# Attention over a token's heads as TensorE products of block-diagonal keys and values

### Which function is being tuned?

```
q = x @ Wq + bq
kv_latent = x @ Wdown + bdown
kv = kv_latent @ Wup + bup
q = q.reshape(B, T, H, Dh)
kv = kv.reshape(B, T, H, 2 * Dh)
k, v = jnp.split(kv, 2, axis=-1)
q = apply_rope(q)
k = apply_rope(k)
att = jnp.einsum('bthd,btgd->bthg', q, k) / jnp.sqrt(jnp.float32(Dh))
att = jax.nn.softmax(att, axis=-1)
out = jnp.einsum('bthg,btgd->bthd', att, v)
out = out.reshape(B, T, D)
return out @ Wout + bout
```

### What does the change do?

The attention over heads is computed by TensorE. Queries, keys and values are projected with features on the partitions, 512 tokens at once; in place of swapping halves for the rotary step, each of queries and keys is projected a second time with swapped weight columns, VectorE multiplies both with tables and GpSimd adds them. Rotated queries and keys and the values are stored to DRAM. From there each chunk is loaded in 24 DMAs so that eight tokens stand on 128 partitions: the queries side by side, the keys and values as a block-diagonal matrix, whose zeros are set once. One product of 32 columns of queries with 128 columns of keys then gives the scores of eight tokens, and likewise for the values after a transpose of the exponentials; four such products stand in four column quarters of the array. The results are divided by the row sums, transposed back, stored to DRAM in eight DMAs, loaded with features on the partitions and projected out. The block tiles of queries, keys and values exist once; most others twice. Projections run two chunks ahead of the attention and the output projection one behind, so there are eleven iterations. The rotary tables are first transposed, stored to DRAM and loaded again by chunk. The stage's loops over chunks are unrolled.

```diff
--- before.py
+++ after.py
@@ -1555,322 +1555,597 @@
...
+PROJECTED = ("latent", "k0", "k0_partner", "k1", "k1_partner", "q0", "q0_partner", "q1", "q1_partner",
+             "v0", "v1")
+ROTATED = ("k0", "k1", "q0", "q1")
...
+def attention_over_heads(nc, sem, tag, x, x_out, ident, weights, rotary, scratch):
...
+        def by_dim(t, n, i):
+            s0 = n * CHUNK + i * GROUPS
+            return t.rearrange("(h d) s -> d h s", d=HD)[:, :, s0:s0 + GROUPS]
...
+            def store_angles():
+                sp.wait_ge(angles_copied, 2)
+                for i in range(2):
+                    for g in range(P // HD):
+                        sp.dma_start(table_dram[i].rearrange("d (j g s) -> g d j s", j=TPC, s=P)[g],
+                                     cos_sin_t[g * HD:(g + 1) * HD, i]).then_inc(angles_stored, DMA)
+                sp.wait_ge(angles_stored, 2 * P // HD * DMA)
+            def load_tables(n):
+                if n >= 2:
+                    sp.wait_ge(read["dve"], count["q1_partner", n - 2][1])
+                for i in range(2):
+                    for h in range(P // HD):
+                        sp.dma_start(table[h * HD:(h + 1) * HD, n % 2, i, :], table_dram[i][:, n * CHUNK:(n + 1) * CHUNK]
+                                     ).then_inc(table_loaded[n % 2], DMA)
...
+            def store_rotated(n, r):
+                done = 4 * n + r
+                m = r % 2
+                sp.wait_ge(rotation_made, done + 1)
+                sp.dma_start((k_dram, q_dram)[r // 2][m * P:(m + 1) * P, n * CHUNK:(n + 1) * CHUNK],
+                             rotated[:, done % 2, :]).then_inc(rotation_stored[done % 2], DMA)
+            def load_queries_keys(n):
+                for b in range(2):
+                    sp.wait_ge(rotation_stored[b], (n + 1) * 2 * DMA)
+                if n:
+                    sp.wait_ge(scores_ready, n * BLOCKS)
+                for i in range(TOKENS):
+                    rows = slice(i * HD, (i + 1) * HD)
+                    sp.dma_start(q_block[rows, 0:H, :], by_dim(q_dram, n, i)).then_inc(qk_loaded[n % 2], DMA)
+                    sp.dma_start(k_block[rows, i, :, :], by_dim(k_dram, n, i)).then_inc(qk_loaded[n % 2], DMA)
+            def load_values(n):
+                sp.wait_ge(values_stored[n % 2], (n // 2 + 1) * 2 * DMA)
+                if n:
+                    sp.wait_ge(result_ready, n * BLOCKS)
+                for i in range(TOKENS):
+                    s0 = n * CHUNK + i * GROUPS
+                    sp.dma_start(v_block[i * H:(i + 1) * H, i, :, :],
+                                 v_dram.rearrange("(g d) s -> g d s", d=HD)[:, :, s0:s0 + GROUPS]
+                                 ).then_inc(values_loaded[n % 2], DMA)
...
+            load_raw(0)
+            load_angles()
+            load_weights()
+            load_raw(1)
+            store_angles()
+            load_tables(0)
+            load_tables(1)
+            sp.wait_ge(constants_set, 4)
+            for it in range(-2, CHUNKS + 1):
+                if 0 <= it - 1:
+                    load_results(it - 1)
+                if 0 <= it < CHUNKS:
+                    load_residual(it)
+                if it + 2 < CHUNKS:
+                    for r in range(4):
+                        store_rotated(it + 2, r)
+                if 0 <= it + 1 < CHUNKS:
+                    load_queries_keys(it + 1)
+                    load_values(it + 1)
+                if 2 <= it + 4 < CHUNKS:
+                    load_raw(it + 4)
+                if 2 <= it + 3 < CHUNKS:
+                    load_tables(it + 3)
+                if 0 <= it - 1:
+                    store_y(it - 1)
...
+            def add_rotated(n, r):
+                done = 4 * n + r
+                b = done % 2
+                pool.wait_ge(read["dve"], count[ROTATED[r] + "_partner", n][1])
+                if done >= 2:
+                    pool.wait_ge(rotation_stored[b], done // 2 * DMA)
+                pool.tensor_tensor(rotated[:, b], rot_a[:, b], rot_b[:, b], ALU.add).then_inc(rotation_made, 1)
...
+            def fill(what, n):
+                here = place[what, n]
+                for unit, at in place.items():
+                    if at == here - 2:
+                        reader, reads = count[unit]
+                        pe.wait_ge(read[reader], reads)
+                return unit_ps[:, here % 2, :]
...
+            def scores_of(n, b):
+                at = n * BLOCKS + b
+                if b == 0:
+                    pe.wait_ge(qk_loaded[n % 2], (n // 2 + 1) * 2 * CHANGED)
+                if at >= 2:
+                    pe.wait_ge(shifted, at - 1)
+                for i in range(4):
+                    for j in range(4):
+                        group = j * QUADS + b * 4 + i
+                        done = pe.matmul(score_ps[32 * j:32 * j + 32, at % 2, i * P:(i + 1) * P], q_block[:, :, group],
+                                         k_block[:, :, :, group].rearrange("p t g -> p (t g)"), start=True, stop=True,
+                                         tile_position=(0, 32 * j))
+                done.then_inc(scores_ready, 1)
+            def results_of(n, b):
+                at = n * BLOCKS + b
+                if b == 0:
+                    pe.wait_ge(values_loaded[n % 2], (n // 2 + 1) * CHANGED)
+                pe.wait_ge(turn_copied, n * len(TURNS) + TURNS.index(("e", b)) + 1)
+                if at:
+                    pe.wait_ge(result_read, at)
+                for i in range(4):
+                    for j in range(4):
+                        group = j * QUADS + b * 4 + i
+                        done = pe.matmul(result_ps[32 * j:32 * j + 32, i * P:(i + 1) * P],
+                                         exps_t[:, at % 2, i * P + 32 * j:i * P + 32 * j + 32],
+                                         v_block[:, :, :, group].rearrange("p t d -> p (t d)"), start=True, stop=True,
+                                         tile_position=(0, 32 * j))
+                done.then_inc(result_ready, 1)
+            def turn(n, of, b):
+                at, turns = n * BLOCKS + b, n * len(TURNS) + TURNS.index((of, b))
+                if of == "e":
+                    pe.wait_ge(exp_made, at + 1)
+                else:
+                    pe.wait_ge(result_read, at + 1)
+                if turns:
+                    pe.wait_ge(turn_copied, turns)
+                for i in range(4):
+                    done = pe.transpose(turned_ps[:, i * P:(i + 1) * P], (exps if of == "e" else attended)[:, at % 2, i * P:(i + 1) * P],
+                                        ident[:, :])
+                done.then_inc(turn_ready, 1)
...
+            pe.wait_ge(angles_loaded, 2 * DMA)
...
+            for it in range(-2, CHUNKS + 1):
+                ahead, here, behind = it + 2, it, it - 1
+                projects, attends = ahead < CHUNKS, 0 <= here < CHUNKS
+                if attends:
+                    scores_of(here, 0)
+                if projects:
+                    pe.wait_ge(front.xt_ready, chunk(ahead).past(DK, DK))
+                    project("latent", ahead)
+                if attends:
+                    scores_of(here, 1)
+                if attends:
+                    turn(here, "e", 0)
+                if projects:
+                    pe.wait_ge(read["act"], count["latent", ahead][1])
+                    project("k0", ahead)
+                    project("k0_partner", ahead)
+                if attends:
+                    scores_of(here, 2)
+                    results_of(here, 0)
+                    turn(here, "e", 1)
+                if projects:
+                    project("k1", ahead)
+                    project("k1_partner", ahead)
+                if attends:
+                    scores_of(here, 3)
+                    results_of(here, 1)
+                    turn(here, "e", 2)
+                if projects:
+                    project("q0", ahead)
+                if attends:
+                    turn(here, "o", 0)
+                if projects:
+                    project("q0_partner", ahead)
+                if attends:
+                    results_of(here, 2)
+                    turn(here, "e", 3)
+                if projects:
+                    project("q1", ahead)
+                if attends:
+                    turn(here, "o", 1)
+                if projects:
+                    project("q1_partner", ahead)
+                if attends:
+                    results_of(here, 3)
+                if projects:
+                    project("v0", ahead)
+                if attends:
+                    turn(here, "o", 2)
+                if projects:
+                    project("v1", ahead)
+                if behind >= 0:
+                    project_out(behind, 0)
+                if attends:
+                    turn(here, "o", 3)
+                if behind >= 0:
+                    project_out(behind, 1)
...
+            def store_results(n):
```

(233 more changed lines are left out.)

268 lines of the change are left out of this document (105 added, 163 removed).

### What does the profiler show before the change?

One profiled execution on the slowest core, in us unless ns is written; L12 is line 12 of the kernel. 1 busy time (PEld: TensorE's weight loads), 2 busy tenths in 40 slices (PEclk: granted clock), 3 DMA queues, 4 the chain that ended last, 5 costly groups with the idle time before them and its releaser, 6 DMA issues. The chain is left out here.

```text
span 6337.9 us, 169186 instructions
## 1 busy us (share of the span) xinstructions
PE 5662.7 (89%) x63492; PEld 3385.3 (53%) x63492; DVE 4182.0 (66%) x6934; ACT 2696.5 (43%) x5424; POOL 1260.9 (20%) x681
## 2 busy tenths in 40 slices
PE   7599999999995986999999999969888989688789
PEld 3245555555553652555555555446554555466655
DVE  5688898888853236888898888332345622899822
ACT  1047776777771221676776777702221111000011
POOL 1497900000000111000000000001221000677700
PEclk9789999999997996899999999979999999777799
DMA  5412201001003133101001010031101110100010
GB/s 175 139 50 79 76 29 33 25 27 33 19 6 121 33 102 102 31 19 33 29 22 33 19 33 19 5 113 37 37 13 58 37 48 27 35 20 20 10 45 27
DMA packets 216611, 288.34 MB, mean 45 GB/s; under 512 B 17186, under 2 KB 188196, under 8 KB 207140
## 3 DMA queue, kind: packets, MB, share of 16 engines
q1 hardware_dynamic: 198180, 246.14, 12.5%
q0 software_dynamic: 4064, 25.18, 1.2%
q10 hardware_dynamic: 13600, 6.56, 0.4%
HBM read 183.19 MB, written 94.11 MB: 44 GB/s over the span
## 5 line engine op out<-in xcount | busy, mean ns | idle before, releaser
L357 DVE TENSOR_REDUCE a_piece_max<-a_first_ps 128x1 f32<-128x512 f32 (+3 forms) x4608 | 2643.4, 639 | 490.1 <-PE a_first_ps L240 457.4
L329 ACT ACTIVATE a_exps<-a_second_ps 128x512 f32<-128x512 f32 (+3 forms) x4608 | 2242.3, 566 | 1109.5 <-PE a_second_ps L240 1105.8
L240 PE MATMUL a_first_ps<-a_k_rows,a_q_rows 96*32 96x512 bf16 (+3 forms) x18432 | 2063.2, 379 | 140.4 <-DMA a_v_cols<-v_cols 99.0
L240 PE MATMUL a_second_ps<-a_q_rows,a_k_rows 98*32 98x512 bf16 (+3 forms) x18432 | 1893.9, 365 | 36.1 <-ACT a_exps L329 26.4
L276 PE MATMUL a_acc_ps<-a_exps,a_v_cols 128*32 128x512 f32 (+3 forms) x9216 | 1244.9, 561 | 1.5 <-issue 1.0
L240 PEld LDWEIGHTS a_first_ps<-a_k_rows,a_q_rows 96*32 96x32 bf16 x18432 | 683.0, 96 | 783.3 <-DVE a_piece_max L357 401.2
L240 PEld LDWEIGHTS a_second_ps<-a_q_rows,a_k_rows 98*32 98x32 bf16 x18432 | 735.0, 97 | 597.6 <-ACT a_exps L329 272.7
L894 POOL MEMSET m_spread<- 16x256 f32 x2 | 0.6, 302 | 2814.4 <-POOLq L1966 2814.4
L1040 PE MATMUL f_up_ps<-f_xt,f_wi 128*128 128x512 f32 x896 | 408.5, 599 | 6.6 <-DMA f_bias_out<-in_L_ffn_down_bias_dram 6.6
L276 PEld LDWEIGHTS a_acc_ps<-a_exps,a_v_cols 128*32 128x32 f32 x9216 | 357.5, 110 | 97.4 <-ACT a_exps L329 4.5
L1051 PE MATMUL f_y_ps<-f_wd,f_act_t 128*128 128x256 f32 x1792 | 392.1, 379 | 0.0
(11 more groups left out here) (216 smaller groups left out, 5471.8 us busy)
## 6 DMA issues: line engine op xcount, KB each, us to landing
v_cols<-p_v_tiles SPq DMA_DIRECT2D x16, 1024.0 KB, 6.9
a_v_cols<-v_cols SPq DMA_DIRECT2D x32, 512.0 KB
f_raw<-x SPq DMA_DIRECT2D x32, 512.0 KB, 4.6
q_parts<-p_parts SPq DMA_DIRECT2D x32, 384.0 KB, 2.7
k_parts<-p_parts SPq DMA_DIRECT2D x32, 384.0 KB, 2.7
a_q_rows<-q_parts SPq DMA_DIRECT2D x32, 384.0 KB
a_k_rows<-k_parts SPq DMA_DIRECT2D x32, 384.0 KB
x<-f_y SPq DMA_DIRECT2D x24, 512.0 KB, 3.2
```

What stands on the lines that cost most here:

```text
L240: done = pe.matmul(out[c:c + 32], left[:, c:c + 32], right, start=start, stop=stop, tile_position=(0, c))
L329: nc.scalar.activation(exps[:, t % NE, start:BANK], second_ps[:, t % NS, start:BANK], ACT.Exp, scale=HD ** -0.5).then_inc(exp_ready, 1)
L357: nc.vector.reduce_max(piece_max[:, qt, piece:piece + 1], first_ps[:, j % FS, 0:width], AX.X).then_inc(first_read, 1)
```

### How fast was the old version?

| | before |
|---|---|
| time, median of 3 (lowest to highest) | 6332.41 us (6327.78 to 6339.79) |
| the profiled execution's own time, and its span | 6339.66 us, 6337.9 us |
| mean granted TensorE clock over the span | 0.925 |
| the touched stage: its first load to the next stage's first load | 5385.57 to 6064.79 us |
| stretch 5385.60 to 6050.00: PE, DVE, ACT, POOL busy | 505.43, 578.41, 45.28, 472.37 us |
| the same stretch: granted clock, DMA share | 0.75, 0.07 |
| one chunk, 5608.80 to 5688.90: PE, DVE, ACT, POOL busy | 64.12, 72.10, 5.46, 58.75 us |

### What was expected?

VectorE bounds the old stage; after the change TensorE's 50 us plus 6 of open loads make 56 per iteration. Eight are 448, less 30, plus 90 start and 22 drain: stage 530, kernel 6185 us, range 6090 to 6290.

### Did it help?

Faster: a run takes 3.3% less time than it did.

The changed kernel takes 6121.52 us (median of 4 runs, 6120.13 to 6136.93); the kernel before took 6335.38 us on the same occasions. The ratio is 0.9667, with a 95% interval of 0.9655 to 0.9679: about 214 us less.

A forecast was written before the change was run, and what follows sets the result against it.

The forecast's parts named there:

- VectorE is the bound, with 26.4 us in the division: Touched stage before: VectorE busy 72 of 80 us per chunk, 26.4 in dividing probabilities, which the change removes.
- TensorE needs 42 to 72 us per chunk, say 50: Changed stage: projections 15 us, transposes 12, output projection 4, block products 10 to 40; 50 taken.
- The transposes: TensorE in the changed stage: 80 instructions at 0.155 us, 12 us per chunk.
- The block products: TensorE in the changed stage: 256 instructions per chunk, 40 us if none overlap, 10 if all four quarters do.
- the way to a slower kernel that the prediction named: No block-product overlap, loads open: 72 plus 12 us per chunk, stage 754, time about 6407; chance of slower 0.13.
- The loads of queries and keys leave 6 us open: 16 loads per chunk, 6 to 8 us plus landing, start late; mostly hidden behind TensorE's projections, 6 us open.
- DMA needs 13 us per chunk: Changed stage: about 8,200 packets of 256 bytes at 26 ns, 13 us.
- The last two: Last two of the eight counted iterations project nothing: 30 us less; the drain after them was put at 22.
- The start: Loading weights, the tables' way through DRAM and the two filling iterations: about 90 us.
- the predicted stage of 530: Touched stage after the change: 530 us in place of 679, 149 less.

### Why was the prediction right, and where its sizes were off?

The prediction said 6185 us, between 6090 and 6290: VectorE bounds the stage, the change takes the score sums and the division off it, and TensorE takes over at about 56 us per chunk of 512 tokens in place of 80. The measured time is 6121.52 us, ratio 0.9667 (0.9655 to 0.9679). Direction and range were right. The saving was sized at 149 us and is 214.

**The main cause.** In the kernel before, each tile of 128 tokens had a GpSimd product of 128x4096 that ran for 8.8 us. VectorE's division of the probabilities, which reads two tiles of SBUF, did not end before it: in all 30 tiles where the two met it ended 0.27 to 0.29 us after the product, 6608 ns on average in one chunk, where the two divisions without a product beside them took 0.42 us. With GpSimd's product cut to a sixteenth and all else left as it was, the division took 425 ns, a chunk 50.0 us in place of 80.1 (49.8 in the changed kernel), and the kernel before 6100.26 us. That is 0.9629 (0.9613 to 0.9645) of its time, a little more than the change itself gains. By that run the product's cost accounts for all that the change gains. The change makes the scores on TensorE instead: GpSimd is busy for 8.7 us of 49.8 in place of 58.8 of 80.1, and VectorE's division reads one input from PSUM and takes 0.65 us for 512 columns.

The Trainium skill states the rule on its page "SBUF — State Buffer", section "Who interferes with whom": a VectorE instruction with two SBUF inputs contends with a GpSimd instruction that reads SBUF, and whichever is issued first keeps the port for the whole instruction. The trace agrees: the divisions end 0.27 to 0.29 us after the product, while beside the same product an addition with one input in PSUM took 0.42 us and a sum 0.41.

The product cost time in two ways, and the runs separate them only in part. The division gives back 24.7 us of VectorE per chunk, and VectorE's wait for TensorE's output projection another 5.4 (5.8 us before, 0.45 with the short product, at a granted clock of 1.00 in place of 0.76). But with the product at full length GpSimd alone would still need its 58.8 us per chunk. By that estimate at most 21 of the 30.1 us could come from the division's wait alone, and the rest needs the shorter product.

**"VectorE is the bound, with 26.4 us in the division."** Right as a reading of busy time; wrong as to what the 26.4 us were. They were counted as work that goes. Since they went either way, the forecast did not suffer. But the prediction did not see that GpSimd's product was behind them. With that product cut to a sixteenth, and VectorE and TensorE still doing all their elementwise work and sums, the kernel took 6100.26 us. That kernel leaves out score terms that the result needs; a correct kernel that only shortens the product was not run.

**"TensorE needs 42 to 72 us per chunk, say 50."** It needs 40.5, just below the bottom. The transposes were counted as 80 instructions and 12 us; a float32 transpose is one MATMUL in the trace, not two like a product, and 40 instructions take about 6.2 us. The block products, given 10 to 40 us, take 16.0: products in four column quarters do run side by side. With the same products issued quarter by quarter a block of 32 instructions took 4.93 us in place of 2.07 and the kernel 6241.79 us, still faster than before. So the way to a slower kernel that the prediction named (no overlap and open loads, 84 us per chunk) gave about 64 us per chunk when the overlap was taken away, with 6.0 us of loads still open. The Trainium skill's page "TensorEngine Tiling (Array Packing)", section "Key Properties", says that different tiles can load weights and multiply in parallel; the trace agrees, with a factor of 2.4.

**"The loads of queries and keys leave 6 us open."** Right in kind, a little small: 7.1 to 12.5 us in the six full iterations, 8.9 on average. The stream for the next norm stands behind the same loads and holds up VectorE's work on the scores as well. With these loads issued ahead of the last two stores of rotated queries, an iteration of the changed kernel took 40.4 us in place of 49.8, and the kernel 6064.97 us. Of the two reasons given (the block tiles exist once; the stores stand ahead), the second is what cost time: the block tiles were still single in that run.

**"DMA needs 13 us per chunk."** Too small: the DMA engines are busy for 0.63 of the iteration read, some 31 us. The sum took the packets of the blocks alone, about 8,200 at 26 ns of one engine; all queues together move 11,943, at about 42 ns (an estimate: 0.63 of 49.7 us on 16 engines, over these packets). Most of it lies beside TensorE's work, so the miss changed the forecast little: with the same DMA work and the loads issued earlier, an iteration took 40.4 us.

**Iterations, start and end.** The six full iterations took 49.8 us on average (5470.53 to 5769.43 us between first scores), not 56: 37 us of the miss. The last two, with no projections, took 25.5 us each with the drain 25 behind them, 76 us in all, where the sum had 104: 28 us. The start, sized at 90 us, took 87.7. Together these are the 67 us between the predicted stage of 530 and the measured 462.5.

### What carries over to other kernels?

When one VectorE operation takes many times what others of its shape take, lay its end beside GpSimd's: a busy time can be a wait for the other engine. Here making the GpSimd operation short gained as much as the rewrite. Ask also what the other engine's own work would still bound. Whether an input in PSUM, as the change has it for the division, would have done as well by itself was not tried. Products of 32 columns ran 2.4 times as fast when consecutive ones went to different column quarters, and the order of two loops decided that: 120 us of the kernel. In a single queue of loads, put what the next iteration starts with ahead of stores that nothing waits for yet: here that was worth 57 us more.

### What did the runs show of the hardware that was not expected?

In these runs TensorE's granted clock was high where it had no gaps. In the kernel before with GpSimd's product cut to a sixteenth it was busy for 49.2 of 50 us and had a granted clock of 1.00, the 2.4 GHz level. With three quarters of TensorE's sums by an identity left out as well, it was busy for 83.2 of 109.4 us, with waits of up to 3.6 us, at a mean of 0.69, between the levels of 1.2 and 2.4 GHz, and the kernel was 38 us slower with less to do. In the changed kernel TensorE stood idle for 7.3 us before the first scores of the chunk shown. From 5622.9 to 5628.4 us, right behind that wait, the granted clock was 0.56, near the 1.2 GHz level, and the first projection took 955 ns per instruction of 512 columns; from 5594 to 5609 us, with TensorE busy throughout, it was 1.00, and the projections of queries, as wide, took 593.

The wait between VectorE and GpSimd may also run the other way. In the kernel before, GpSimd's product of probabilities and values, 128x1792, took 5.72 us where, at the pace of its 128x4096 in 8.77, it would take 3.84 (an estimate). VectorE's product of two SBUF tiles, 2.56 us long, had begun just ahead of it. Where GpSimd began 0.10 us behind VectorE it took 5.72 us, and where it began 0.18 behind, 5.64, so that it ended 5.82 us after VectorE's start either way. That fits a wait for VectorE's product, but no tile has the one without the other, so it is not shown.
